# When a fused decoder kernel quantises the weights of its feed-forward layers

## The edit

The loads of wup and wdn go from the middle of SyncE's list to the end of ScalarE's first loads; rhsT moves ahead of posT and wr1. VectorE's sums of the weights go from step 0 to step -1, all of its work on rhsT from steps 12 to 14 to step 0, TensorE's transposes of it from step 17 to step 1, and the ternary operations from steps 2 to 5 to steps 2 and 3, two in a step. On VectorE these now stand behind `kexp`, at the end of a step, and no longer ahead of `qT`. GpSimd's four operations go from steps 12 to 15 to steps 3, 4, 4 and 5.

```diff
--- before.py
+++ after.py
@@ -207,10 +207,9 @@
                 if at_step(s, -2):
                     sp.dma_start(wo0_sb[:, :], wo0T).then_inc(wo0_loaded, 16)
                     sp.dma_start(*frames(3, 6)).then_inc(x_early, 16)
+                    sp.dma_start(rhsT_sb[:, :], rhsT).then_inc(ffn_loaded, 16)
                     sp.dma_start(posT_sb[:, :], posT).then_inc(r_loaded, 16)
                     sp.dma_start(wr1_sb[:, :], wr1).then_inc(r_loaded, 16)
-                    for dst, src in ((wup_sb, wupT), (wdn_sb, wdnT), (rhsT_sb, rhsT)):
-                        sp.dma_start(dst[:, :], src).then_inc(ffn_loaded, 16)
                     sp.dma_start(*frames(6, NB)).then_inc(x_loaded, 16)
                 if at_step(s, 2):
 
@@ -324,10 +323,10 @@
                     pool.tensor_tensor(vexp[p][:, :].rearrange("p (g c) -> p g c", g=G), v_sb[p][:, :].unsqueeze(1).to_broadcast([SK, G, D]),
                                        vmask_sb[:, :].rearrange("p (g c) -> p g c", g=G), ALU.mult).then_inc(A0["vexp"], 1)
                 for k, w, change in ((0, wup_sb, hsq[:, :]), (1, wdn_sb, relw[0][:, 512:512 + DFF])):
-                    if at_step(s, 12 + 2 * k):
-                        pool.wait_ge(setup_v, 8 + 2 * k)
+                    if at_step(s, 3 + k):
+                        pool.wait_ge(setup_v, 17 + 2 * k)
                         link(pool.tensor_tensor(change, change, w[:, :], ALU.subtract))
-                    if at_step(s, 13 + 2 * k):
+                    if at_step(s, 4 + k):
                         link(pool.tensor_tensor(w[:, :], w[:, :], change, ALU.add))
 
             def ffn0(s, par):
@@ -407,6 +406,8 @@
             act.dma_start(wk0_sb[:, :], wk0T).then_inc(attn0_loaded, 16)
             for dst, src in ((kmask_sb, kmask), (causal_sb, causal)):
                 act.dma_start(dst[:, :], src).then_inc(masks_loaded, 16)
+            for dst, src in ((wup_sb, wupT), (wdn_sb, wdnT)):
+                act.dma_start(dst[:, :], src).then_inc(ffn_loaded, 16)
             act.wait_ge(consts, 5)
             load_table(ACT.Exp)
 
@@ -640,6 +641,12 @@
                 ins.then_inc(setup_v, 1)
                 dve.wait_ge(setup_v, sv[0])
 
+            def ternary(k, w, change):
+
+                link(dve.tensor_scalar(change, w[:, :], tiny[k][:, 2:3], None, ALU.is_lt))
+                link(dve.scalar_tensor_tensor(out=change, in0=w[:, :], scalar=tiny[k][:, 1:2], in1=change,
+                                              op0=ALU.is_gt, op1=ALU.subtract))
+
             def attn0(s, par):
                 t, p = s - 1, 1 - par
                 if on(t):
@@ -705,32 +712,6 @@
                     norm_stats(A0, t, p)
                 if at_step(s, -3):
                     dve.tensor_copy(ident_bf[:, :], ident_sb[:, :]).then_inc(ident_set, 1)
-                if at_step(s, 0):
-                    dve.wait_ge(ffn_loaded, 16 * 3)
-                    for k, w in enumerate((wup_sb, wdn_sb)):
-                        link(dve.tensor_reduce(out=tiny[k][:, 0:1], in_=w[:, :], op=ALU.add, axis=AX.X, apply_absolute_value=True))
-                if at_step(s, 1):
-                    dve.wait_ge(setup_p, 2)
-                    for k in range(2):
-                        link(dve.tensor_copy(tiny[k][:, 1:2], PS[:, 5, k:k + 1]))
-                        link(dve.tensor_scalar(tiny[k][:, 2:3], tiny[k][:, 1:2], -1.0, None, ALU.mult))
-                for k, w, change in ((0, wup_sb, hsq[:, :]), (1, wdn_sb, relw[0][:, 512:512 + DFF])):
-                    if at_step(s, 2 + 2 * k):
-                        link(dve.tensor_scalar(change, w[:, :], tiny[k][:, 2:3], None, ALU.is_lt))
-                    if at_step(s, 3 + 2 * k):
-                        link(dve.scalar_tensor_tensor(out=change, in0=w[:, :], scalar=tiny[k][:, 1:2], in1=change,
-                                                      op0=ALU.is_gt, op1=ALU.subtract))
-                high, scale, inverse = tiny[0][:, 3:4], tiny[1][:, 3:4], rstd2[0][:, 0:1]
-                if at_step(s, 12):
-                    link(dve.tensor_reduce(out=high, in_=rhsT_sb[:, :], op=ALU.max, axis=AX.X, apply_absolute_value=True))
-                    link(dve.tensor_scalar(scale, high, 1e-12, 1.0 / 127.0, ALU.max, ALU.mult))
-                    link(dve.reciprocal(inverse, scale))
-                if at_step(s, 13):
-                    link(dve.tensor_scalar(qx[0][:, :], rhsT_sb[:, :], inverse, MAGIC, ALU.mult, ALU.add))
-                    link(dve.tensor_scalar(qx[1][:, :], qx[0][:, :], MAGIC, 127.0, ALU.subtract, ALU.min))
-                if at_step(s, 14):
-                    link(dve.tensor_scalar(qx[0][:, :], qx[1][:, :], -127.0, None, ALU.max))
-                    link(dve.tensor_copy(fin[0][:, :], scale.to_broadcast([D, D])))
                 t, p = s + 1, 1 - par
                 if on(t):
                     dve.wait_ge(A0["qkv_ps"], t + 1)
@@ -749,10 +730,30 @@
                 if on(t):
                     dve.tensor_tensor(heads(kexp[p], HG), PS[:, 4, S:S + SK].unsqueeze(1).to_broadcast([D, HG, SK]),
                                       kmask_sb[:, :].unsqueeze(2).to_broadcast([D, HG, SK]), ALU.mult).then_inc(A0["kexp"], 1)
-                if at_step(s, NB + 1):
+                if at_step(s, -1):
+                    dve.wait_ge(ffn_loaded, 16 * 3)
+                    for k, w in enumerate((wup_sb, wdn_sb)):
+                        link(dve.tensor_reduce(out=tiny[k][:, 0:1], in_=w[:, :], op=ALU.add, axis=AX.X, apply_absolute_value=True))
+                if at_step(s, 0):
+                    high, scale, inverse = tiny[0][:, 3:4], tiny[1][:, 3:4], rstd2[0][:, 0:1]
+                    link(dve.tensor_reduce(out=high, in_=rhsT_sb[:, :], op=ALU.max, axis=AX.X, apply_absolute_value=True))
+                    link(dve.tensor_scalar(scale, high, 1e-12, 1.0 / 127.0, ALU.max, ALU.mult))
+                    link(dve.reciprocal(inverse, scale))
+                    link(dve.tensor_scalar(qx[0][:, :], rhsT_sb[:, :], inverse, MAGIC, ALU.mult, ALU.add))
+                    link(dve.tensor_scalar(qx[1][:, :], qx[0][:, :], MAGIC, 127.0, ALU.subtract, ALU.min))
+                    link(dve.tensor_scalar(qx[0][:, :], qx[1][:, :], -127.0, None, ALU.max))
+                    link(dve.tensor_copy(fin[0][:, :], scale.to_broadcast([D, D])))
+                if at_step(s, 1):
                     dve.wait_ge(setup_p, 4)
-                    link(dve.tensor_copy(qrhs[:, :], PS[:, 3, 0:D]))
-                    link(dve.tensor_copy(rhs_scale[:, :], PS[:, 3, D:2 * D]))
+                    for k in range(2):
+                        link(dve.tensor_copy(tiny[k][:, 1:2], PS[:, 5, k:k + 1]))
+                        link(dve.tensor_scalar(tiny[k][:, 2:3], tiny[k][:, 1:2], -1.0, None, ALU.mult))
+                    link(dve.tensor_copy(qrhs[:, :], PS[:, 5, D:2 * D]))
+                    link(dve.tensor_copy(rhs_scale[:, :], PS[:, 5, 2 * D:3 * D]))
+                if at_step(s, 2):
+                    ternary(0, wup_sb, hsq[:, :])
+                if at_step(s, 3):
+                    ternary(1, wdn_sb, relw[0][:, 512:512 + DFF])
             def ffn0(s, par):
 
 
@@ -997,7 +998,7 @@
                     return last
 
                 if at_step(s, 2):
-                    pe.wait_ge(setup_v, 6)
+                    pe.wait_ge(setup_v, 15)
                 t, p = s - 2, par
                 if on(t):
                     pe.wait_ge(A0["scaled"], 4 * t + 3)
@@ -1057,10 +1058,12 @@
                                       probT0[g][:, q * S:(q + 1) * S], start=(g == 0), stop=(g == G - 1))
                     last.then_inc(A0["av0"], 1)
                 if at_step(s, 1):
-                    pe.wait_ge(setup_v, 2)
+                    pe.wait_ge(setup_v, 9)
                     pe.wait_ge(r_set, 4)
                     for k in range(2):
                         mm(PS[:, 5, k:k + 1], mean_w[:, :], tiny[k][:, 0:1]).then_inc(setup_p, 1)
+                    pe.transpose(PS[:, 5, D:2 * D], qx[0][:, :], ident_sb[:, :]).then_inc(setup_p, 1)
+                    mm(PS[:, 5, 2 * D:3 * D], fin[0][:, :], ident_sb[:, :]).then_inc(setup_p, 1)
                 t, p = s + 1, 1 - par
                 if at_step(t, 0):
                     constant_products(4)
@@ -1106,18 +1109,13 @@
                     for m in (6, 7):
                         last = mm(PS[:, 6, (m % 2) * NPOS:(m % 2 + 1) * NPOS], cols(wr1_sb, m, 2 * DK), posT_sb[:, :])
                     last.then_inc(r_ps, 1)
-                if at_step(s, NB + 1):
-                    pe.wait_ge(setup_v, 17)
-                    pe.wait_ge(A0["probs"], 64)
-                    pe.transpose(PS[:, 3, 0:D], qx[0][:, :], ident_sb[:, :]).then_inc(setup_p, 1)
-                    mm(PS[:, 3, D:2 * D], fin[0][:, :], ident_sb[:, :]).then_inc(setup_p, 1)
             def ffn0(s, par):
                 if on(s):
                     if at_step(s, 0):
                         pe.wait_ge(setup_g, 2)
```

(2 more changed lines are left out.)

## The program it belongs to

```python
x = x + L0_xattn(layernorm(x), ctx, ctx, ...)     # 16 heads, causal, output projection
x = x + L0_ffn(layernorm(x), w_up, w_down)        # ternary weights, see below
x = x + L1_xattn(layernorm(x), ctx, ctx, mask, ...)  # 16 heads of 64, relative positions, gate, layernorm
x = x + L1_ffn(layernorm(x), rhs)                 # int8 product, see below

def _ternary_linear(x, w):                        # in L0_ffn, once for w_up, once for w_down
    alpha = jnp.mean(jnp.abs(w))
    w_t = jnp.sign(w) * (jnp.abs(w) > 0.5 * alpha).astype(w.dtype)
    w_q = w + jax.lax.stop_gradient(w_t - w)
    rms = jnp.sqrt(jnp.sum(x * x, axis=-1, keepdims=True)) / jnp.sqrt(d)
    return jnp.einsum('bsd,fd->bsf', x / (rms + EPS), w_q)

def _L1_ffn_ref(lhs, rhs):
    lhs_scale, rhs_scale = _absmax_scale(lhs, (2,)), _absmax_scale(rhs, (0,))
    q_lhs = jnp.clip(jnp.round(lhs / lhs_scale), -127, 127).astype(jnp.int8)
    q_rhs = jnp.clip(jnp.round(rhs / rhs_scale), -127, 127).astype(jnp.int8)
    return dot(q_lhs, q_rhs) * lhs_scale * rhs_scale
```

## Where the time went without the edit

| what | value |
|---|---|
| median of 3 runs | 470.71 us (469.63 to 473.62) |
| the profiled execution | 469.63 us, its span 467.8 us |
| granted clock, mean | 0.989 |
| busy in the span | PE 95%, DVE 85%, ACT 80%, POOL 55% |
| `attn0` | about 5 to 131 us; one step of the steady part 7.19 us |

### Its profile

How to read it: one execution, slowest core, us unless ns; L and a number is a source line. 1 busy time by engine, 2 the same in 40 slices (tenths; PEclk the granted TensorE clock), 3 DMA queues, 4 the chain that set the end, 5 groups by cost and what they waited for, 6 DMA issues and landing times.

```text
span 467.8 us, 15917 instructions
## 1 busy us (share of the span) xinstructions
PE 444.8 (95%) x5635; PEld 333.3 (71%) x5635; DVE 397.4 (85%) x1316; ACT 372.8 (80%) x1467; POOL 256.9 (55%) x370
## 2 busy tenths in 40 slices
PE   8999999999779989899999999999999999999981
PEld 7556666666547777677888788788788788788760
DVE  5899988899568966698889988988989989988974
ACT  1999898898925565698898888888888888889971
POOL 2678878788936640024434544544643643645694
PEclk9999999999989999999999999999999999999997
DMA  7150000000000004896646656556566566466200
GB/s 224 39 188 22 13 7 11 11 7 8 1 1 0 1 1 108 220 211 161 147 112 151 148 115 159 139 117 157 135 140 155 114 159 150 109 159 147 47 8 22
DMA packets 54383, 44.74 MB, mean 96 GB/s; under 512 B 43952, under 2 KB 49328, under 8 KB 54320
## 3 DMA queue, kind: packets, MB, share of 16 engines
q1 hardware_dynamic: 53616, 43.59, 38.3%
q10 hardware_dynamic: 704, 0.32, 0.3%
HBM read 22.92 MB, written 20.97 MB: 94 GB/s over the span
## 4 chain that ended last, share of the span: by engine, by line
PE 85%; ACT 6%; DVE 4%; POOL 2%; issue 1%; SPq 1%; DMA 1%; POOLq 0%; DVEq 0%; ACTq 0%
PE PS L981 70%; PE PS L995 6%; PE PS L1160 6%; ACT prob L490 2%; PE PS L1142 1%; ACT prob L417 1%; DMA mask<-in_mask 1%; PE PS L1284 1%; POOL prob L303 1%; SPq L232 1%; PE PS L1244 0%; PE PS L1132 0%; PE PS L1021 0%; ACT fin L584 0%; SPq L240 0%
## 5 line engine op out<-in xcount | busy, mean ns | idle before, releaser
L349 POOL TENSOR_TENSOR prob<-prob,rsum 128x480 f32<-128x480 f32 x64 | 63.1, 987 | 108.1 <-DVE rsum L863 58.2
L490 ACT ACTIVATE prob<-prob,nmax 128x120 f32<-128x120 f32 x256 | 98.6, 395 | 2.4 <-DVE nmax L955 2.3
L417 ACT ACTIVATE prob<-PS,nmax 128x120 f32<-128x120 f32 x256 | 88.8, 412 | 0.1
L303 POOL TENSOR_TENSOR prob<-prob,rsum 128x480 f32<-128x480 f32 x64 | 62.6, 991 | 19.9 <-DVE rsum L696 12.7
L417 ACT ACTIVATION_READ_ACCUMULATOR prob<-PS,nmax 128x1 f32 x256 | 65.8, 260 | 0.0
L490 ACT ACTIVATION_READ_ACCUMULATOR prob<-prob,nmax 128x1 f32 x256 | 51.5, 201 | 0.0
L981 PE MATMUL PS<-rT,qv 64*32 64x152 f32 x2048 | 47.6, 295 | 1.5 <-DVE prob L836 0.9
L995 PEld LDWEIGHTS PS<-ident,prob 128*120 128x120 f32 x256 | 27.8, 137 | 25.9 <-issue 14.1
L981 PE MATMUL PS<-xnT,wq 128*128 128x128 f32 x288 | 43.2, 286 | 0.4 <-ACT xnT L565 0.4
L981 PEld LDWEIGHTS PS<-ctx,wk 128*128 128x128 f32 x288 | 37.1, 192 | 7.7 <-issue 6.5
L981 PE MATMUL PS<-wv,ctx 128*120 128x512 f32 (+1 forms) x96 | 40.4, 502 | 0.1
(11 more groups left out here) (195 smaller groups left out, 1117.8 us busy)
## 6 DMA issues: line engine op xcount, KB each, us to landing
rel_scratch<-relw SPq DMA_DIRECT2D x128, 152.0 KB, 2.7
relr<-rel_scratch SPq DMA_DIRECT2D x64, 240.0 KB, 4.2
ctx<-in_ctxT SPq DMA_DIRECT2D x32, 60.0 KB, 1.9
out_x<-fin SPq DMA_DIRECT2D x16, 64.0 KB, 1.6
x_all<-in_x SPq DMA_DIRECT2D x1, 640.0 KB, 6.7
wr<-in_wr SPq DMA_DIRECT2D x1, 512.0 KB, 4.9
wq<-in_wq SPq DMA_DIRECT2D x1, 512.0 KB, 3.7
wk<-in_wk SPq DMA_DIRECT2D x1, 512.0 KB, 4.5
```

What stands on the lines that cost most here:

```text
L303: return pool.tensor_tensor(pr, pr, cols(rsum[p], g, HG).unsqueeze(2).to_broadcast([S, HG, SK]), ALU.mult)
L349: return pool.tensor_tensor(pr, pr, cols(rsum[p], g, HG).unsqueeze(2).to_broadcast([S, HG, SK]), ALU.mult)
L417: last = act.activation(cols(prob[p], n, SK), cols(scores, q, SK), ACT.Exp, bias=nmax[p][:, n:n + 1], accum_out=ssum[p][:, n:n + 1])
L490: last = act.activation(cols(pr, n, SK), cols(pr, n, SK), ACT.Exp, bias=bias[:, n:n + 1], accum_out=total[:, n:n + 1])
```

## Measured

The kernel now needs 1.4% more time.

| | before | after |
|---|---|---|
| median | 471.94 us (469.63 to 473.62) | 478.53 us (477.94 to 481.0) |
| profiled execution, its span | 469.63, 467.8 us | 480.16, 478.4 us |
| granted clock, mean | 0.989 | 0.976 |

The ratio is 1.0137, 95% interval 1.0097 to 1.0176: 6.6 us slower by the medians, and outside the range. The traced execution of the changed kernel is one of its slower ones (its executions span 475.66 to 481.0 us), and that of the kernel before is the fastest of its four, so that the two traces lie 10.6 us apart, 4 us more than the medians.

What follows compares the result with a forecast made beforehand. The prediction took TensorE as busy without a gap in the steady first attention stage, VectorE and ScalarE about 91% each. From 470.7 us, head +2.5 and tail -1.8 gave 471.4 us, range 468.3 to 474.8 us.

Steps and rivals of the forecast that it cites:

- the list of who waits: First attention stage: VectorE's added work stands behind kexp and ahead of the maxima that ScalarE's exponentials wait for.
- TensorE is busy without a gap and setup work sits in small slack: Steady part of the first attention stage: TensorE never idle, VectorE and ScalarE about 91% busy each, setup in small slack.
- VectorE's whole extra work of steps -1 to 3: Head of the first attention stage: added reductions, rhsT operations and paired ternary operations on VectorE cost 1.3 us.
- the late wr: Head: wup and wdn loading earlier on a second queue delay the load of wr and everything behind it, 1.2 us.
- 0.4 us of relief: First attention stage, steps 4 and 5: relieved by the change, which takes 0.4 us off the head's cost.
- 0.4 us for two GpSimd operations in one step: First attention stage, counted in the head: two GpSimd operations in one step cost 0.4 us.
- a clock that might stay up behind the transition: Strongest faster case: shorter transition gap keeps up the clock (0.70 from 137 to 142 us), wr unhurt; saves 2 to 3 us, 468 us.
- the sum of the head: Start of the first attention stage: all costs of the earlier loads and setup work together, +2.5 us.
- The tail: End of the first attention stage, into the feed-forward: setup work gone from there saves 1.8 us.
- the copies to qrhs and rhs_scale: Copies from 131.85 us, ahead of the feed-forward's normalisation: their removal from there saves 0.8 us.
- GpSimd's addition to wdn: End of the stage: 1.28 us ahead of the scaling TensorE awaits; removal saves 1.0 us, part held back by ScalarE's exponentials.
- the 1.11 us with which the forecast reckoned: VectorE, steps 2 and 3: each holds ternary operations of 0.84 + 1.11 us, where it held one of the two.

## Review

### Why the prediction was wrong: two pairs in the way

**The measured outcome.** The kernel became 1.37% slower (1.0137, interval 1.0097 to 1.0176; 471.94 to 478.53 us), where 471.4 us and no change that counts was forecast. The main cause is crowding in steps 2 to 4: two ternary operations of VectorE in one step, right ahead of the maxima and of the copy of v, and two setup operations of GpSimd in one step, ahead of the scaling of the probabilities. With VectorE's operations spread over steps 2 to 5 and GpSimd's over steps 4, 5, 12 and 13, and all the rest of the change kept, the ratio to the kernel before is 1.0011 (0.9979 to 1.0043).

In the traces the loss is in two places. Up to VectorE's fourth copy of xnT, where step 2 begins for these operations, it is 3.15 us: 1.1 us by a later wr, 0.7 us in step 1, where TensorE waits 0.8 us for VectorE's copy to rhs_scale, and the rest a clock of 0.64 from 12 to 16 us (two traces with the same loads and the same work, and a full clock there, have this copy 1.7 and 1.9 us later than before). The five steps behind that copy took 45.30 us instead of 36.21 us, 9.1 us more: 2.4 us for the ternary pairs (38.65 us with GpSimd's work late, at full clock), 2.4 us for GpSimd's early work (41.03 us with both at full clock, the gaps filled), and 4.3 us for the low clock.

**The shares of the median.** With only GpSimd's four operations put back to steps 12 to 15 the ratio falls from 1.0137 to 1.0079: 0.58%, or 2.7 us, is the early GpSimd work. From there to the spread kernel it is 0.68%, or 3.2 us. Each of the two differences has an interval of 0.4 to 0.5% to each side, so that both are only just told from nothing. The second can't be put down to the pairs by the traces: the five steps took 38.65 us with the pairs and 38.97 us with the operations spread. The two traces differ by 2.4 us at the end, and 2.0 us of that stand before the fourth copy of xnT, where both kernels do the same work. What spreading took away for certain is the long gaps of TensorE, 1.31 and 1.81 us, behind which the clock fell in the changed kernel's trace; that this makes the 0.68% is argued, not shown. The pairs put alone into the kernel before gave only 1.0036 (0.9996 to 1.0075).

**The copy of v was missing in the list of who waits behind VectorE's work.** That TensorE is busy without a gap and setup work sits in small slack was right. The forecast gave VectorE's whole extra work of steps -1 to 3 1.3 us beyond the late wr, less 0.4 us of relief, 0.9 us in all. The traces show 0.7 us in step 1 and 2.4 us in the five steps, 3.1 us. The failed step is the list of who waits: it had the maxima for ScalarE, and not the copy of v. That copy empties PSUM bank 4 for TensorE's transposes: the four transposes write all 512 columns of that bank, v's 128 among them, and wait for it. TensorE stood idle 1.31 us for it where a pair stood behind kexp, and 1.81 us where GpSimd ran beside the second pair. With the operations one in a step, still behind kexp, it waited 0.30 to 0.89 us in each of four steps, 2.3 us in all. With the same pairs ahead of qT, the longest such wait was 0.2 us, the five steps took 37.29 us and the time was 1.0005 of before.

**"0.4 us for two GpSimd operations in one step" was the term of the sum off by the largest factor.** It measured 2.7 us by the ratios (early against late), and 2.4 us by the traces at full clock. Two things make it: 2.6 us of additions and subtractions between vexp and the scaling, where GpSimd was busy 52.0 of 64 us before (40 to 104 us), which leaves 1.3 us in a step of 7.19 us, so that TensorE waited 1.11 us (1.32 us in another trace); and the subtraction of wup that ran beside VectorE's second ternary operation and stretched it from 0.75 to 1.65 us, on the very path that held back v. At the old place in steps 12 to 15 each operation had a step of its own.

**The half clock was put at one end only.** The forecast spoke of a clock that might stay up behind the transition, and put no clock into the sum of the head. At the transition it did stay up: 1.00 from 134 to 152 us, where the kernel before had 0.70 from 137 to 142 us, and full in all four traces with the rhs work early. Against the trace of the kernel before this saved 0.2 us (from ScalarE's first xnT of `ffn0` to the end 333.75 us instead of 333.95 us). Against the three other traces with the old transition, where the low clock lasted longer, it is 1.0 to 2.6 us: they took 334.8 to 335.9 us there, and the four with the new one 333.3 to 333.8 us. This belongs to what the spread kernel's ratio of 1.0011 balances. At the head the clock fell, to 0.50 from 36 to 38 us and from 46 to 52 us, behind gaps of 1.31 and 1.81 us. In single traces this is worth up to 4.3 us in five steps; filling the two gaps with products that change nothing kept the clock in its trace, but gave 476.93 us and no gain over four executions. That the clock adds to the loss is seen, how much of the median it makes is open.

**The late wr was about right in size.** 1.2 us was forecast; the copy that needs it came 1.1 us later. The loads moved alone gave 1.0020 (0.9994 to 1.0046), 1 us or nothing. But of three traces with the loads of before, TensorE waited for wr not at all in one, 0.3 us in another and 1.8 us in the third, so a share of this is a lottery of every execution; of the traces with the early loads it was 1.0 to 1.8 us.

**The tail was right in kind: 1.8 us forecast, 1.35 us measured.** From VectorE's last copy of xnT in the first stage to ScalarE's first in `ffn0` it is 24.99 us before (25.0 us in all four traces with the old transition) and 23.64 us after, and 23.64 us too in the spread kernel. With GpSimd's work late it is 24.09 us: the copies to qrhs and rhs_scale were worth 0.90 us (0.8 forecast), and GpSimd's addition to wdn 0.45 us (1.0 forecast). The addition was 1.28 us long; that ScalarE's exponentials, busy until 125.5 us, held back more of it than the forecast allowed is likely, and no run tests it.

### What to carry to other kernels

Once-only work in the slack of a pipeline is priced by step: what does it stand ahead of, for every engine, and does a buffer or a PSUM bank come free behind it? Here the place was as dear as the number: behind kexp the ternary operations cost 2.4 to 2.8 us in the traces, in pairs or one in a step, and 1.1 us in pairs ahead of qT. Two in a step made gaps of over 1 us on TensorE, one in a step did not. When work moves on two engines at once, look also at which operations now run side by side, and compare what the end of a stage gains (1.35 us here) with what the crowded steps lose.

### What the runs showed of the hardware

- VectorE's `scalar_tensor_tensor` on 128x512 took 0.75 us when GpSimd was idle at its start or at a 128x1 operation, and longer when one on a whole tile in SBUF was under way: 1.11 us in the kernel before, 1.25 and 1.38 us in the spread one, 1.65 us in the changed one. In each of these it ended 0.54 or 0.55 us after that GpSimd operation. So the 1.11 us with which the forecast reckoned was already a stretched one. The other way round, in the kernel with the pairs ahead of qT, GpSimd's 1.27 us product to vexp took 1.55 us when it started 0.3 us after VectorE's operation.
- A gap of 1.31 us on TensorE, between 32.3 and 34.4 us, was followed by a low clock in the changed kernel and in that with the pairs alone (0.66 from 36 to 40 us in both), and by a full one with GpSimd's work late (1.00), with the same work around it. At the wait for wr it was the same: behind 1.63 us the clock was 0.59 from 12 to 16 us with only the loads moved, behind 1.61 us it was 1.00 in the spread kernel. The gap itself does not decide.
- The executions of one kernel spread by 1 to 2% (469.5 to 478.5 us for the kernel before on one chip), with a mean clock of 0.975 to 0.989 in those of the changed one. With ten executions of a kernel the intervals were 0.3 to 0.4% to each side, so that a difference of 0.4% is not told from nothing.
